# A DLRM tower: split vectors and 128-row products against plain vectors and 32x32 products

### What is the reference?

```python
e = jnp.stack([tbl_0[ids[:, 0]], ..., tbl_31[ids[:, 31]]], axis=1)   # 512 x 32 x 256
iu, ju = jnp.triu_indices(32, k=1)
z = jnp.einsum('bnd,bmd->bnm', e, e)[:, iu, ju]                      # 512 x 496
h = jnp.concatenate([z, dense_ctx], axis=1)                          # 512 x 512
h = jnp.maximum(h @ W_top1 + b_top1, 0.0)                            # 512 x 512
h = jnp.maximum(h @ W_top2 + b_top2, 0.0)                            # 512 x 256
y = h @ W_top3                                                       # 512 x 1
```

### Which lines change?

- The transposed vectors stay plain fp32 and are copied once, by ScalarE or (every third fill from the 15th on) by VectorE. The halving and the adding are gone.
- Each sample's 32x32 product is a matmul of its own with 32 output partitions, 1,024 in all. The products of a batch are given in two half runs.
- Four more tables are looked up, for the second half of the samples only. So gathers are 104 instead of 112. Of each two chunks the products of both high parts are given ahead of those of the low parts, and TensorE's program starts with nine matmuls of the identity.
- The program is unrolled, in 14 rounds of three fills. Row buffers are 28 in a ring.
- The weights of layer 1 are in one triangle only; the dense inputs and the bias of layer 1 take the unused rows of `pairs`.
- Layer 1 of the last block is computed batch by batch with the pairs as the stationary operand, so that its result has samples in rows; it is copied and transposed back.

```diff
-LOOKED_UP = 4
-GROUP = P // N_FIELDS
-BATCH = 8
-HALF = BATCH // 2
-SAMPLES = BATCH * GROUP
+LOOKED_UP = 4, 8
+PER_GATHER = 4
+SAMPLES = P // PER_GATHER
+GROUP = QUADS
+GROUPS = SAMPLES // GROUP
+HALF_BATCHES = 8
+HALF = HALF_BATCHES * SAMPLES
+GATHERS = [(N_FIELDS - n) // PER_GATHER for n in LOOKED_UP]
+FILLS = [[2] * (n // 2) + [1] * (n % 2) for n in GATHERS]
...
+KEEP = 7
+ROWS = 28
+TABLES = 2
+TABLE_IDS = 4
+ONE_HOTS = 8
+AHEAD = 4
+WARM_UP = 9
+FIRST_IDS = 4
+LAST_QUADS = range(2), range(2, QUADS)
+COPIED_BY_ACT = 0, 3
+TURNED_BY_ACT = 0, 1, 3
+FILLS_BEHIND = {5: (0, 1, 2), 8: (3, 4, 5), 10: (6, 7, 8), 12: (9, 10, 11), 14: (12, 13)}
+EARLY = 14
+ROUND_FILLS = 3
+LEAD_DOTS = [[0], [2], [4], [6], [8], [10], [13], [15], [17], [19], [21], [24], [26], [28]]
+TRAIL_DOTS = [[1], [3], [5], [7], [9], [11, 12], [14], [16], [18], [20], [22, 23], [25], [27], [29]]
+ROUNDS = len(LEAD_DOTS)
+LEAD_TWOS = [2, 2, 2, 2] + [0] * (ROUNDS - 4)
+TRAIL_TWOS = [2, 2, 2, 2] + [0] * (ROUNDS - 4)
+TWOS_IN = [lead + trail for lead, trail in zip(LEAD_TWOS, TRAIL_TWOS)]
+LAYER1_IN = {5: (0, [0, 1, 2]), 6: (0, [3, 4, 5]), 7: (0, [6, 7]), 8: (1, [0, 1]), 9: (1, [2, 3, 4]),
+             10: (1, [5, 6, 7]), 12: (2, [0, 1, 2, 3]), 13: (2, [4, 5, 6, 7])}
+LAYER2_IN = {8: 0, 11: 1}
+LAYER3_IN = {9: 0, 12: 1}
+FOUND_BANKS = [(0, 1), (2, 3), (0, 1), (2, 3), (4, 0), (1, 4), (0, 1), (4, 0)]
+MOVES_IN = {2: 0, 4: 1, 6: 2, 7: 3, 9: 4, 11: 5, 13: 6}
...
+        xt = sb("xt", [P, KEEP, DC, SAMPLES, N_FIELDS])
+        pairs = sb("pairs", [P, 2, JJ, BLOCK])
...
+        dots_ps = [bank[:].rearrange("p (u g j) -> p u g j", u=UNIT, g=GROUPS) for bank in banks[2:4]]
+        l1_ps = [[bank[:, n * BLOCK:(n + 1) * BLOCK] for n in range(N1)] for bank in (banks[4], banks[0])]
+        l2_ps = [banks[1][:, n * BLOCK:(n + 1) * BLOCK] for n in range(N2)]
+        l3_ps = banks[1][0:1, N2 * BLOCK:(N2 + 1) * BLOCK]
+        flip_ps = [bank[:, 0:P] for bank in (banks[0], banks[4], banks[0], banks[3])]
+        turn_ps = [bank[:, P:2 * P] for bank in (banks[0], banks[4], banks[0], banks[3])]
+        last_l2_ps = [bank[:, 0:BLOCK] for bank in (xt_ps[2], xt_ps[0])]
+        last_l3_ps = xt_ps[1][0:1, 0:BLOCK]
...
+        def by_dve(f):
+            return f >= EARLY and f % 3 == 0 or f == NF - 1
+        def moved_fills(f):
+            on_dve = sum(by_dve(g) for g in range(f + 1))
+            return f + 1 - on_dve, on_dve
+        def fill_parts(f):
+            n, u = batch_fill(f)
+            at, fields = PER_GATHER * sum(fills_of(n)[:u]), PER_GATHER * fills_of(n)[u]
+            to = xt[:, n % KEEP, :, :, at:at + fields]
+            bank = xt_ps[f % 3][:, 0:DC * SAMPLES * fields]
+            return (to.rearrange("d c s (t f) -> d (c s) t f", f=PER_GATHER),
...
+        def moves(v, s, batches=range(UNIT)):
+            b, at = v // UNIT, v % UNIT * UNIT
+            first, number = batches[0], len(batches)
+            bank, u = dots_place(v * UNIT + first)
+            for q in range(QUADS):
+                skip = int(q == 0)
+                to = pairs[Q * q:Q * (q + 1), b % 2, skip:, (at + first) * SAMPLES:(at + first + number) * SAMPLES]
+                source = dots_ps[bank][Q * s:Q * (s + 1), u:u + number, :, q * JJ + skip:(q + 1) * JJ]
+                to = to.rearrange("i j (u m) -> i j u m", m=SAMPLES)[:, :, :, s * GROUPS:(s + 1) * GROUPS]
+                yield to, source.rearrange("i u g j -> i j u g")
...
+            for k in range(LOOKED_UP[1]):
+                if k >= TABLE_IDS:
+                    sp.wait_ge(one_hot_ready, (k - TABLE_IDS + 1) * CHUNKS)
                 if k:
-                    sp.dma_start(small_ids_sb[:, k % 2, :],
-                                 small_ids[:, k, :].to_broadcast([KR, B])).then_inc(small_ids_in[k], 16)
+                    of = looked_up_for(k)
+                    sp.dma_start(small_ids_sb[:, k % TABLE_IDS, of], small_ids[:, k, of].to_broadcast([KR, of.stop - of.start])
+                                 ).then_inc(small_ids_in[k % TABLE_IDS], 16)
                 for c in range(0, CHUNKS, 2):
-                    sp.dma_start(small_sb[:, k % 2, c:c + 2, :],
-                                 small_tables[k][:, c:c + 2, :]).then_inc(small_in[k][c // 2], 16)
-            for to, source in ((b1_sb, b1), (b2_sb, b2), (w3_sb, w3)):
-                sp.dma_start(to[:], source).then_inc(biases_in, 16)
+                    if k >= TABLES:
+                        sp.wait_ge(chunk_used, (k - TABLES) * CHUNKS + c + 2)
+                    sp.dma_start(small_sb[:, k % TABLES, c:c + 2, :],
+                                 small_tables[k][:, c:c + 2, :]).then_inc(small_in[k % TABLES][c // 2], 16)
+                    if k == 0 and c == 0:
+                        sp.dma_start(ids_sb[:], ids).then_inc(ids_in, 16)
+                if k == 1:
+                    for to, source in ((b2_sb, b2), (w3_sb, w3)):
+                        sp.dma_start(to[:], source).then_inc(biases_in, 16)
+                    sp.wait_ge(no_pairs_zeroed, 1)
+                    load_dense(0)
+                    load_dense(1)
...
+            for f in range(NF):
+                if fill_gathers(f)[-1] >= ROWS:
+                    pool.wait_ge(transposed, next(e for e in range(f) if fill_gathers(f)[-1] - ROWS in fill_gathers(e)) + 1)
+                for i in fill_gathers(f):
+                    if i == FIRST_IDS:
+                        pool.wait_ge(ids_ready, 2)
                     nc.gpsimd.indirect_dma_start(
-                        rows[:, slot, :], None, table,
-                        bass.IndirectOffsetOnAxis(ap=row_ids[:, m * GATHERS + t:m * GATHERS + t + 1], axis=0)).then_inc(gathered[slot], 16)
+                        rows[:, i % ROWS, :], None, table, bass.IndirectOffsetOnAxis(ap=row_ids[:, i:i + 1], axis=0)
+                    ).then_inc(gathered[i % ROWS], 16)
...
-            def take_b(b, n, u):
-                dve.wait_ge(a_ready, b * BATCHES * FILLS + (n * FILLS + u + 1))
-                to, fields = xt_fill(n, 1, u)
-                nc.vector.tensor_tensor(to, fill_ps(n, u, fields), xt_fill(n, 0, u)[0],
-                                        ALU.subtract).then_inc(b_ready, 1)
...
-            def take_dots(b, n, h):
-                dve.wait_ge(aa_taken, b * BATCHES * 2 + (2 * n + h + 1))
-                to, ab = products(n, h, 1)
-                nc.vector.tensor_tensor(to, ab, to, ALU.add).then_inc(dots_taken, 1)
...
+            def take_xt(f):
+                if by_dve(f):
+                    dve.wait_ge(transposed, f + 1)
+                    nc.vector.tensor_copy(*fill_parts(f)).then_inc(xt_dve, 1)
+            def take_kept(n):
+                if n % 2:
+                    dve.wait_ge(found_kept, all_kept(LOOKED_UP[half_of(n)]))
+                    if n >= KEEP:
+                        dve.wait_ge(dots_done, n - KEEP + 1)
+                    nc.vector.tensor_copy(*kept_parts(n)).then_inc(kept_dve, 1)
...
-            def take_a(b, n, u):
-                act.wait_ge(transposed, b * BATCHES * FILLS + (n * FILLS + u + 1))
-                to, fields = xt_fill(n, 0, u)
-                nc.scalar.copy(to, fill_ps(n, u, fields)).then_inc(a_ready, 1)
...
+            def keep_found(two):
+                if 2 * (two + 1) % CHUNKS == 0:
+                    k = 2 * two // CHUNKS
+                    act.wait_ge(chunk_used, (k + 1) * CHUNKS)
+                    of = looked_up_for(k)
+                    for c in range(DC):
+                        nc.scalar.copy(kept[:, c, of, kept_at(k)], banks[FOUND_BANKS[k][c]][:, of]).then_inc(found_kept, 1)
+            def take_xt(f):
+                if not by_dve(f):
+                    act.wait_ge(transposed, f + 1)
+                    nc.scalar.copy(*fill_parts(f)).then_inc(xt_act, 1)
...
+                k = 2 * two // CHUNKS
+                of = looked_up_for(k)
+                for part in (high, low):
+                    for i in range(2 * two, 2 * two + 2):
+                        c = i % CHUNKS
+                        if part is high:
+                            pe.wait_ge(one_hot_ready, i + 1)
+                        if i % 2 == 0:
+                            pe.wait_ge(high_ready if part is high else low_ready, two + 1)
                         for d in range(DC):
+                            if c == 0 and part is high and kept_before(k, d):
+                                pe.wait_ge(found_kept, kept_before(k, d))
                             last = nc.tensor.matmul(
-                                found_ps[k % 2][d], part[:, i % RING, d * P:(d + 1) * P], one_hot[:, i % RING, :],
+                                banks[FOUND_BANKS[k][d]][:, of], part[:, k % TABLES, c, d * P:(d + 1) * P],
+                                one_hot[:, i % ONE_HOTS, of],
                                 start=(c == 0 and part is high), stop=(c == CHUNKS - 1 and part is low))
-                    last.then_inc(chunk_used, 1)
-            def fill(b, n, u):
```

(212 more changed lines are left out.)

562 lines of the change are left out of this document (239 added, 323 removed).

### What does the profiler show before the change?

How to read it: one execution, slowest core, us unless ns; L and a number is a source line. 1 busy time by engine, 2 the same in 40 slices (tenths; PEclk the granted TensorE clock), 3 DMA queues, 4 the chain that set the end, 5 groups by cost and what they waited for, 6 DMA issues and landing times.

```text
span 231.3 us, 2991 instructions
## 1 busy us (share of the span) xinstructions
PE 159.4 (69%) x976; PEld 138.9 (60%) x976; DVE 137.5 (59%) x256; ACT 114.1 (49%) x198; POOL 113.2 (49%) x118
## 2 busy tenths in 40 slices
PE   0097497004997577584986775199769759969995
PEld 0075375003785466474976763098659749959994
DVE  0363564104898479999639566753878793793500
ACT  2111462005775759594543658181756944663521
POOL 1777777763787767377556676465730000000000
PEclk9999679655899999887699999569988988996799
DMA  2555555556995333223223233223220000000000
GB/s 67 173 177 176 183 191 181 191 182 189 269 317 165 89 96 91 71 79 102 72 90 103 82 91 92 78 71 101 82 77 0 0 1 3 0 0 0 3 0 0
DMA packets 10055, 22.76 MB, mean 98 GB/s; under 512 B 2647, under 2 KB 2775, under 8 KB 10044
## 3 DMA queue, kind: packets, MB, share of 16 engines
q0 software_dynamic: 5376, 14.69, 21.4%
q1 hardware_dynamic: 4408, 7.67, 10.2%
q10 hardware_dynamic: 260, 0.26, 0.4%
HBM read 22.61 MB, written 0.00 MB: 98 GB/s over the span
## 4 chain that ended last, share of the span: by engine, by line
PE 41%; DVE 21%; issue 18%; ACT 10%; another core or an unknown queue 5%; DMA 4%; DVEq 1%; ACTq 0%
PE dots_ps L516 10%; DVE xt L269 9%; PE xt_ps L535 8%; PE mlp_ps L563 8%; PE dots_ps L550 6%; ACT xt L378 5%; DVE pairs L290 5%; DVE summed L283 4%; DMA chunk_rows_sb<-chunk_rows 4%; PE xt_ps L563 3%; PE mlp_ps L575 2%; ACT kept L371 2%; DVE one_hot L315 1%; PE mlp_ps L557 1%
## 5 line engine op out<-in xcount | busy, mean ns | idle before, releaser
L257 POOL DMA_INDIRECT rows<-table,row_ids x112 | 112.5, 1005 | 57.7 <-issue 30.2
L269 DVE TENSOR_TENSOR xt<-xt_ps,xt 128x512 fp32r<-128x512 f32 x64 | 64.5, 1010 | 39.8 <-ACT xt L378 35.2
L378 ACT CAST xt<-xt_ps 128x512 fp32r<-128x512 f32 x64 | 60.9, 951 | 46.4 <-PE xt_ps L535 31.4
L550 PE MATMUL dots_ps<-xt 128*128 128x256 f32 x256 | 48.7, 324 | 10.2 <-DVE xt L269 5.3
L535 PE MATMUL xt_ps<-ident,rows 128*128 128x128 f32 x224 | 41.0, 305 | 12.6 <-DVE xt L269 12.0
L516 PE MATMUL dots_ps<-one_hot,high 125*128 125x512 f32 x64 | 24.3, 466 | 34.3 <-DVE low L320 27.9
L550 PEld LDWEIGHTS dots_ps<-xt 128*128 128x128 f32 x256 | 38.5, 214 | 13.2 <-issue 8.0
L535 PEld LDWEIGHTS xt_ps<-ident,rows 128*128 128x128 f32 x224 | 29.6, 156 | 18.6 <-DVE xt L269 14.3
L516 PEld LDWEIGHTS dots_ps<-one_hot,high 125*128 125x128 f32 x64 | 12.9, 221 | 38.1 <-issue 34.2
L563 PE MATMUL mlp_ps<-pairs,w_sb 128*128 (+1 forms) x208 | 31.1, 297 | 2.6 <-DVE pairs L290 2.6
L423 ACT CAST high<-small_sb 125x512 fp32r<-125x512 f32 x16 | 10.0, 627 | 42.1 <-issue 25.7
(11 more groups left out here) (30 smaller groups left out, 65.2 us busy)
## 6 DMA issues: line engine op xcount, KB each, us to landing
small_sb<-small_tables SPq DMA_DIRECT2D x16, 250.0 KB
w_sb<-w SPq DMA_DIRECT2D x8, 256.0 KB
rows<-table,row_ids POOLq DMA_INDIRECT x112
small_ids_sb<-small_ids SPq DMA_DIRECT2D x3, 250.0 KB
w_sb<-w SPq DMA_DIRECT2D x1, 512.0 KB
small_ids_sb<-small_ids ACTq DMA_DIRECT2D x1, 250.0 KB
ids_sb<-ids SPq DMA_DIRECT2D x1, 112.0 KB, 4.1
w1d_sb<-w1d SPq DMA_DIRECT2D x1, 32.0 KB
```

The lines of the kernel that those rows point to most:

```text
L257: nc.gpsimd.indirect_dma_start(rows[:, slot, :], None, table, bass.IndirectOffsetOnAxis(ap=row_ids[:, m * GATHERS + t:m * GATHERS + t + 1] ...
L269: nc.vector.tensor_tensor(to, fill_ps(n, u, fields), xt_fill(n, 0, u)[0], ALU.subtract).then_inc(b_ready, 1)
L378: nc.scalar.copy(to, fill_ps(n, u, fields)).then_inc(a_ready, 1)
L550: last = nc.tensor.matmul(dots_ps[h][:, g % HALF, :, :], x[:, 0, :], x, start=(c == 0), stop=(c == DC - 1))
```

### How long did it take before?

| | before |
|---|---|
| median, lowest, highest of 3 runs | 206.69, 206.21, 207.07 us |
| span of the profiled execution, 2991 instructions | 231.3 us |
| TensorE matmul / weight load busy | 159.4 / 138.9 us |
| VectorE / ScalarE / GpSimd busy | 137.5 / 114.1 / 113.2 us |
| mean granted TensorE clock | 0.875 |

### What was predicted before the run?

The prediction took TensorE to bound: 117 us of lookups, transposes and layers plus both kinds of products, 159 to 200 us, taken as 165 us; with 11 us of start and 12 us of waits, 188 us, range 171 to 208 us.

### Did it help?

The edit saved 21.0% of the run time.

The kernel after takes 162.52 us (median of 6 runs, 161.82 to 164.67) against 206.09 us for the kernel before beside it: a ratio of 0.790, with a 95% interval of 0.785 to 0.795.

A forecast was written before the change was run, and what follows sets the result against it.

The forecast's parts named there:

- Step 1: Kernel before: no engine is full because ScalarE (0.95 us), then VectorE (1.01 us), take each fill before its bank is free.
- the split: Each fill of transposed vectors taken by ScalarE, then VectorE; the change was to remove VectorE's 64 fill subtractions, 64.5 us.
- Step 2: TensorE in the kernel after: it should bound, with work of 159 to 200 us, taken as 165 us.
- 208 transposes: TensorE's transposes in the kernel after: 44 us, priced at 0.85 us for four.
- 128 turned products: Last block's products on TensorE: 28 us alone, about 12 us with overlap.
- Step 3: The 1,024 products of 32 x 32 on TensorE: 55 us by columns, about 30 us with four column strips overlapping.
- the strongest rival: Small products load weights as long as they multiply, nothing overlaps: 0.1 us each, 105 us, time about 220 us; slower 0.18.
- upper bound of 55 us without overlap: The 1,024 small products on TensorE, priced by columns at the transposes' price, with no overlap of strips: 55 us.
- Step 4: Time added to TensorE's work in the kernel after: 11 us of start and 12 us of waits.
- Step 5: Other engines: VectorE from 137.5 to about 95 us, ScalarE from 114.1 to about 100 us, GpSimd near 130 us with gaps.

### Why the forecast of 188 us had the direction and missed the size

**The main cause.** Two things in the change carry most of the 43.6 us. The first is a detail of the host code that the list of the change above leaves out and for which the prediction has no term: the small tables are padded from 125 rows to 128 rows a chunk, so that a load goes to 128 partitions. With 125 rows put back, the kernel after took 200.99 us instead of 162.52 us; the padding alone took the kernel before from 205.16 to 186.04 us. The second is the 32 x 32 products, four strips of output partitions in turn. In the kernel before with plain vectors and each fill and product taken by one engine once, the time was 188.15 us with them and 204.62 us with plain 128 x 128 products; and with the products of one strip in succession instead, the kernel after took 186.41 us.

These rows give the GB/s of all transfers from 5 to 25 us: the kernel before, the same with the padding alone, the kernel after, and the kernel after with 125 rows put back:

```profile
5.00:25.00 20.00, 10.40 (x40) 8.07 (x40) 7.30 (x15) 2.71 (x5) 15.28 (x15) 1.00 0.54 173
```

```profile
5.00:25.00 20.00, 15.09 (x64) 12.13 (x65) 13.82 (x25) 9.94 (x14) 15.00 (x15) 1.00 0.82 260
```

```profile
5.00:25.00 20.00, 19.86 (x98) 16.41 (x98) 18.06 (x39) 13.07 (x21) 15.73 (x15) 1.00 0.96 311
```

```profile
5.00:25.00 20.00, 12.77 (x40) 9.73 (x40) 8.67 (x18) 3.09 (x5) 15.48 (x15) 0.76 0.55 182
```

Columns are the window, its length, busy time and count of TensorE matmul, weight load, VectorE, ScalarE and GpSimd, then clock, share and GB/s of the DMA. TensorE is busy 19.86 us of the 20 us in the kernel after, and 12.77 us with 125 rows put back.

The Trainium skill, in "DMA: Bandwidth & Descriptors", section "Why a DMA increments its semaphore by 16 and not by 1", says that a DMA uses the largest number of engines up to 16 that divides the slowest dimension of both its sides, and that with a hardware queue each engine used posts one write to the semaphore. By that rule 125 partitions get 5 engines and 128 get 16; the trace agrees, with 11 writes a load and with five packets in flight for sixteen.

**Step 1, "the split is why no engine is full": wrong as the cause.** The prediction took the two engines behind each fill for what kept TensorE waiting. The waits were real: ahead of its fills and products TensorE idled 22.8 us, and 1.8 us without them. Yet the kernel before with each fill and product taken once, and plain 128 x 128 products, took 204.62 us against 204.54 us: the products rose from 48.7 to 65.7 us of TensorE, which used up most of the gain. And with each fill taken a second time, the kernel after took only 3.7 us more. A gain was seen only where the small products came with the plain vectors: both in the kernel before gave 188.15 us; the small products with the split kept were not run. Part of the idle time that the prediction gave to the split belonged to the lookup stage. In one window of it TensorE is busy 1.07 us of 16 us, at a clock of 0.60:

```profile
39.00:55.00 16.00, 1.07 (x7) 0.69 (x5) 2.29 (x4) 0.62 (x1) 9.41 (x10) 0.60 0.54 176
```

The list of waits before has that stage's waits under "issue" for the most part:

```profile
PE dots_ps L516 <- DVE low L320: 27.9, 3, 15.0
ACT high L423 <- issue: 25.7, 6, 14.8
...
ACT high L423 <- DMA small_sb<-small_tables: 7.8, 2, 5.9
```

That these 25.7 us too were waits for the tables is inferred: with each fill and product taken once, the same copies of ScalarE wait 31.5 us with the tables' load as the releaser, and with the padding alone they wait 3.6 us for it and none under "issue".

**Step 2, the sum for TensorE: right that TensorE bounds, too high by 20 us.** This is the step that made most of the miss: 188 us were forecast, the profiled span is 162.8 us, and 19.8 of these 25 us lie in this sum (165 us for 145.2 us), 5 us in the start and the waits.

| term | predicted | measured busy |
|---|---|---|
| lookups | 45 us | 48.4 us |
| 208 transposes | 44 us | 28.6 us |
| layer 1, three blocks | 21 us | 24.6 us |
| layer 2 | 7 us | 8.2 us |
| 1,024 products (two for each sample) | 30 to 55 us | 27.5 us |
| 128 turned products | 12 to 28 us | 8.1 us |
| layer 3, warm-up and turning back | no term | 7.9 us |

The measured terms add up to 153 us, 8 us more than the 145.2 us, as they overlap one another. The 165 us left 48 us for the two kinds of products, which took 35.6 us. The term that was mis-sized most is that of the transposes. The price was 0.85 us for four, read from the chain at 109.06 us. These are the window ahead of it, the window around it, and the one around the layer 1 piece at 130.00 us:

```profile
103.20:106.60 3.40, 0.85 (x6) 0.42 (x4) 3.30 (x9) 2.56 (x5) 2.56 (x3) 1.00 0.32 93
106.60:113.40 6.80, 5.55 (x26) 5.56 (x27) 4.64 (x9) 2.76 (x5) 3.85 (x5) 0.54 0.28 84
```

```profile
127.00:134.00 7.00, 5.48 (x42) 4.82 (x41) 4.11 (x8) 4.82 (x8) 4.19 (x5) 1.00 0.24 73
```

The granted clock was 0.54 around the transposes, so nearly all of it at 1.2 GHz, after a stretch in which TensorE was busy 0.85 us of 3.4 us. The layer 1 piece came from a stretch at 2.4 GHz. Two prices of one sum came from two clocks. In the kernel before with single taking, small products and padding, the chain has four transposes at the higher clock:

```profile
16.89 0.44 PE xt_ps L525 x4
```

At 0.44 us for four, 208 are 23 us; in the kernel after ten in a row take 1.24 us, by which 208 are 26 us.

**Step 3, the small products: right in the mechanism, a little below the forecast.** The products took 27.5 us where about 30 us were forecast with overlap: 26.9 ns for a product with the strips in turn, and 58.8 ns with one strip in succession. So the strongest rival, 0.1 us each and a time of 220 us, didn't come about even with one strip in succession. The upper bound of 55 us without overlap comes near the 60.2 us of the products with one strip in succession, but by luck: it counts a product's columns once, while a product has two records, and prices them at the half clock, and the two errors cancel. The Trainium skill, in "TensorE: Matmul & The Clock Gate", Part 3 "Packing small matmuls — row/col tiling", gives 2.38 fold for three column tiles of 32 on 512 columns. Four on 32 columns gave 2.2 fold here by the rows.

**Step 4, 23 us of start and waits: near by luck.** The span has 17.6 us outside TensorE's busy time. But the forecast takes the tables to arrive in time and gives no reason for it. With 125 rows put back, the kernel after has a span of 199.4 us with TensorE busy 156.3 us, so 43 us outside of it, of which the 23 us are about half: it is the padding, which the forecast didn't have, that kept them near. In the profiled execution before, the first 84 us alone had 84 - 46.5 = 37.5 us of such time.

**Step 5, the other engines: right in direction.** VectorE came to 82.8 us for some 95 us and ScalarE to 75.2 us for some 100 us; a fill's copy of 128 x 512 takes ScalarE 0.59 us in the kernel after, not about 1 us. Plain fp32 isn't what shortened it: in the kernel before with plain vectors taken once, a copy of the same size to plain fp32 takes 1.07 us. The kernel after also copies the numbers in another order, four fields at a time; whether that is the cause was not tested. GpSimd's stream, forecast near 130 us, ends with a landing at 127.6 us, and now stands in the chain with 20%.

**The means of the prediction.** Its 0.95 and 1.01 us for ScalarE's and VectorE's part of a fill, and the sums of 64.5 and 15.0 us, are those of the page's groups, and those of the fills mix two shapes. With shapes apart, a fill of 128 x 512 took 1.06 and 1.13 us. The groups of the page:

```profile
L269 DVE TENSOR_TENSOR xt<-xt_ps,xt 128x512 fp32r<-128x512 f32 x64 | 64.5, 1010 | 39.8 <-ACT xt L378 35.2
L378 ACT CAST xt<-xt_ps 128x512 fp32r<-128x512 f32 x64 | 60.9, 951 | 46.4 <-PE xt_ps L535 31.4
...
L315 DVE TENSOR_SCALAR one_hot<-small_ids_sb,chunk_rows_sb 125x512 fp32r<-125x512 int32 x32 | 15.0, 502 | 23.2 <-issue 8.4
```

**What stays open.** The kernel before with single taking, 32 x 32 products and the padding took 176.03 us, which is 29 us of the gain; 13.5 us more lead to the kernel after. They lie in the rest of the rewrite (the order of the rounds, the longer rings and earlier loads, 104 gathers for 112, fills by threes, the last block's layer 1), which wasn't taken apart. The parts don't add up singly either: the padding is worth 19 us in the kernel before, 12 us beside the small products, and 38.5 us in the kernel after with its eight tables.

### What carries over to other kernels?

Look at the partition count of every load on the path before costing any engine: 125 rows instead of 128 cost this kernel 38.5 us of 201 us, and the sign of it was a stage in which the DMA moved some 180 GB/s while TensorE and ScalarE waited. Small matmuls to different strips of output partitions should go from strip to strip, not one strip in succession: 27.5 us for 60.2 us here. Before an instruction's price is taken from a row, read the granted clock of that row's stretch.

### What did the runs show of the hardware that was not expected?

- Loads to 125 partitions end in 11 small writes fewer than loads to 128, and in the kernel before had most often five packets in flight and never more than seven from 5 to 25 us, where those to 128 had most often 16 and up to 20; eight tables so loaded made ScalarE wait 64.8 us for them.
- Of matmuls of 128 x 32 on 32 columns, two records a product, a product takes 26.9 ns with four output strips in turn and 58.8 ns with one strip in succession, though each record shows about 200 ns in both orders.
- A plain fp32 product of 128 x 128 x 128 took 257 ns of TensorE (65.7 us for 256), and the fp32r product of twice the columns 190 ns (48.7 us for 256, a part of it at the lower clock).
